# One signal instead of two from TensorE to VectorE for each quad of a pairwise interaction

## The diff under test

TensorE raises `t_filled` once behind all matmuls of a quad's transform, and VectorE waits for it once, ahead of the first half. `reduced` is raised only behind the quads in `SIGNALS`: the even ones and the last ones of a block of eight or of a chunk. Whoever waits for a quad's sum waits for the next signal at or behind it.

```diff
+SIGNALS = [at for at in range(TOTAL)
+           if at % 2 == 0 or at % QUADS % PER_KT == PER_KT - 1 or at % QUADS == QUADS - 1]
+
+
+def summed_by(at):
+
+    return next(k for k, signal in enumerate(SIGNALS) if signal >= at) + 1
...
-                wait(sp, reduced, (t - 1) * QUADS + PER_KT * (KT - 1) + 1)
+                if t > 0:
+                    sp.wait_ge(reduced, summed_by((t - 1) * QUADS + PER_KT * (KT - 1)))
...
-                act.wait_ge(reduced, t * QUADS + min((kt + 1) * PER_KT, QUADS))
+                act.wait_ge(reduced, summed_by(t * QUADS + min((kt + 1) * PER_KT, QUADS) - 1))
...
-                wait(dve, reduced, at - PROD_SLOTS + 1)
+                if at >= PROD_SLOTS:
+                    dve.wait_ge(reduced, summed_by(at - PROD_SLOTS))
+                dve.wait_ge(t_filled, at + 1)
                 for half, banks in enumerate(halves_of(n)):
                     pair = (2 * at + half) % PAIR_BANKS
-                    dve.wait_ge(t_filled, 2 * at + half + 1)
...
-                    last.then_inc(t_filled, 1)
+                last.then_inc(t_filled, 1)
...
-                last.then_inc(reduced, 1)
+                if at in SIGNALS:
+                    last.then_inc(reduced, 1)
```

## What the kernel has to compute

```python
# 2048 rows, 40 fields of 32 values, looked up in 40 tables
e = stack([tbl_f[ids[:, f]] for f in range(40)], axis=1)
i, j = triu_indices(40, k=1)                       # 780 pairs
z = einsum('bke,kef,bkf->bk', e[:, i], W, e[:, j])
h = concatenate([z, dense_ctx], axis=1)            # 780 + 16
h = maximum(h @ W_top1 + b_top1, 0)                # 512
h = maximum(h @ W_top2 + b_top2, 0)                # 256
y = h @ W_top3
```

## Baseline

| what | us |
|---|---|
| median of 3 runs | 720.17 (719.4 to 721.11) |
| the profiled execution's own time | 718.61 |
| its span | 716.7 |
| TensorE matmuls busy | 644.1 (90%) |
| VectorE busy | 574.4 (80%) |
| GpSimd busy | 469.8 (66%) |
| ScalarE busy | 66.9 (9%) |

### Profiler output for the unedited kernel

One profiled execution on the slowest core, in us unless ns is written; L12 is line 12 of the kernel. 1 busy time (PEld: TensorE's weight loads), 2 busy tenths in 40 slices (PEclk: granted clock), 3 DMA queues, 4 the chain that ended last, 5 costly groups with the idle time before them and its releaser, 6 DMA issues.

```text
span 716.7 us, 10889 instructions
## 1 busy us (share of the span) xinstructions
PE 644.1 (90%) x4656; PEld 186.6 (26%) x4656; DVE 574.4 (80%) x569; ACT 66.9 (9%) x83; POOL 469.8 (66%) x487
## 2 busy tenths in 40 slices
PE   3696888888999999999989999999989999999998
PEld 1221222222223222232222222222222222222243
DVE  6687999999987878988987778987988888888700
ACT  5210010100000001011000010011000000000102
POOL 6777777777777777777777777777777777400000
PEclk9999899999999999999999999999999999999999
DMA  8930020110000002002000020000000000000000
GB/s 278 383 98 13 14 73 15 39 47 13 14 14 15 14 13 75 13 14 73 15 15 14 14 67 21 14 14 14 16 14 14 15 14 14 9 1 1 1 0 0
DMA packets 19143, 26.94 MB, mean 38 GB/s; under 512 B 8660, under 2 KB 16468, under 8 KB 17560
## 3 DMA queue, kind: packets, MB, share of 16 engines
q0 software_dynamic: 15360, 7.90, 6.3%
q1 hardware_dynamic: 3008, 16.00, 6.0%
q10 hardware_dynamic: 728, 2.37, 1.0%
HBM read 26.22 MB, written 0.01 MB: 37 GB/s over the span
## 4 chain that ended last, share of the span: by engine, by line
PE 60%; DVE 17%; POOL 14%; issue 7%; DMA 1%; ACT 1%; DVEq 0%; SPq 0%; POOLq 0%
PE tps L532 24%; PE mlp_ps L598 16%; DVE prods L508 15%; PE zps L554 14%; POOL rows L348 14%; PE tps L598 4%; DVE hot L454 2%; PE mlp_ps L581 2%; PE zps L541 0%; DMA base<-in_bases 0%; ACT zs L361 0%; DMA rows<-in_table,idx 0%; DVE eT L466 0%; ACT eT L394 0%; DVEq L202 0%
## 5 line engine op out<-in xcount | busy, mean ns | idle before, releaser
L348 POOL DMA_INDIRECT rows<-in_table,idx x480 | 469.1, 977 | 149.1 <-issue 145.7
L508 DVE TENSOR_TENSOR prods<-tps,eT 128x1024 f32<-128x1024 f32 (+1 forms) x440 | 495.3, 1168 | 87.1 <-PE tps L532 86.9
L532 PE MATMUL tps<-eT,weights 32*128 32x512 f32 x1680 | 243.0, 642 | 51.6 <-DVE prods L508 46.3
L554 PE MATMUL zps<-prods,select 128*32 128x512 f32 x1680 | 216.6, 603 | 4.3 <-ACT zs L361 2.9
L532 PEld LDWEIGHTS tps<-eT,weights 32*128 32x128 f32 x1680 | 66.8, 183 | 213.5 <-DVE prods L508 164.9
L598 PE MATMUL mlp_ps<-zs,w1s 128*128 128x512 f32 x182 | 89.0, 613 | 0.0
L554 PEld LDWEIGHTS zps<-prods,select 128*32 128x32 f32 x1680 | 38.4, 108 | 162.2 <-DVE prods L508 88.8
L581 PE MATMUL mlp_ps<-hot,parts 128*32 128x512 bf16 x960 | 65.1, 405 | 14.6 <-DVE hot L454 11.2
L454 DVE TENSOR_SCALAR hot<-ids,code 128x2048 bf16<-128x2048 int16 (+1 forms) x80 | 59.2, 775 | 0.8 <-DMA ids<-in_hot_ids 0.7
L598 PEld LDWEIGHTS mlp_ps<-zs,w1s 128*128 128x128 f32 x182 | 31.5, 189 | 54.0 <-issue 53.2
L581 PEld LDWEIGHTS mlp_ps<-hot,parts 128*32 128x32 bf16 x960 | 29.2, 102 | 59.7 <-issue 31.3
(11 more groups left out here) (26 smaller groups left out, 44.8 us busy)
## 6 DMA issues: line engine op xcount, KB each, us to landing
ids<-in_hot_ids SPq DMA_DIRECT2D x9, 1024.0 KB, 6.3
rows<-in_table,idx POOLq DMA_INDIRECT x480, 2.3
w1s<-in_w ACTq DMA_DIRECT2D x1, 1792.0 KB, 8.7
zs<-in_hot_table SPq DMA_DIRECT2D x3, 512.0 KB, 8.6
weights<-in_wt SPq DMA_DIRECT2D x1, 1088.0 KB, 16.0
zs<-in_hot_ids SPq DMA_DIRECT2D x1, 1024.0 KB
weights<-in_wt SPq DMA_DIRECT2D x1, 960.0 KB, 13.7
weights<-in_wt SPq DMA_DIRECT2D x1, 704.0 KB, 11.7
```

The lines of the kernel that those rows point to most:

```text
L348: pool.indirect_dma_start(rows[:, k % ROW_SLOTS, m * EMB:(m + 1) * EMB], None, table, bass.IndirectOffsetOnAxis(ap=idx[:, g, t, m:m + 1], ...
L508: last = dve.tensor_tensor(prods[:, at % PROD_SLOTS, r:to + 1, :], tps[:, pair, r % 2:to % 2 + 1, :], eT[:, (t * GROUPS + c) % ET_SLOTS, : ...
L532: last = pe.matmul(tps[:, (2 * at + half) % PAIR_BANKS, r % 2, :], weights[part, n, :], eT[part, slot, :], start=True, stop=True)
L554: last = pe.matmul(zps[EMB * r:EMB * (r + 1), :], select[:, off:off + EMB], prods[:, at % PROD_SLOTS, r, :], start=kt < KT - 1 and n == fi ...
```

## Expected

It took TensorE as the limit beside the top layers, elsewhere a TensorE-VectorE chain going round once in 5.45 us. Later products added 50 x 0.07 = 3.5 us, a little more with further waits, signals nothing: 723.5 us, range 718.5 to 728 us.

## On the chip

New time over old: 1.0026, so close to no change.

The changed kernel took 721.21 us, the median of 42 executions (717.82 to 722.57), against 719.13 us of the kernel before in 42 executions (716.26 to 722.19) on the same chips. The ratio is 1.0026, with a 95% interval of 1.0017 to 1.0034: slower by about 1.9 us; the two medians stand 2.1 us apart. The three executions of before that stood ahead of the forecast had a median of 720.17 us, 1.0 us above the one of 42.

The account below looks back on a forecast made before the run.

Parts of the forecast that it names:

- The signals cost TensorE nothing: Transforms and sums on TensorE: removing 212 mid-transform signals and nearly half behind sums gains nothing; otherwise up to 9 us back.
- The coarser signal of the sums delays nobody: Sums on the path: no delay, since TensorE reaches the next even transform only behind the even sum.
- In TensorE's limit the delay is absorbed: Beside the top layers, where TensorE is the limit: VectorE's later start on a transform's first product costs nothing.
- The second half lags the first by 0.07 us: Transform on TensorE: VectorE's first product waits about 0.07 us longer, estimated from weight-load starts; 0.15 us if matmuls spread more.
- Some 50 transforms on the chain pass it on: TensorE-VectorE chain: about 20 transforms between 120 and 420 us, some 50 in the whole, pass the delay to a product.
- the later products: VectorE's first products, started only when the transform's second half is out: 50 x 0.07 = 3.5 us, a little more.

## Afterwards

### Why the prediction was wrong in size

The main cause of the measured loss is that the first product of a quad has to wait for the whole transform. With the transform's two signals made one and nothing else changed the kernel took 721.85 us against 718.71 us; with only the sums' signal made coarser it took 718.74 us. The step of the prediction that failed is the size of this delay: it put the second half of a transform 0.07 us behind the first, and the product came 0.035 us later. Point by point:

- "The signals cost TensorE nothing": right. The next group starts 1.07 us after a transform with two signals and with one, and 1.85 or 1.86 us after two sums with a signal between them and without. (The prediction's 1.07 and 1.92 us for the sums are their durations in the trace, not the time to the next group; the conclusion doesn't change.) The Trainium skill, page "TensorE: Matmul & The Clock Gate", section "The cost: per-tile semaphore tail", says that signals of matmuls serialize at completion and that each adds 26.3 ns to the tail. By that, an estimate from the page, 92 fewer behind sums could give back 2.4 us. The runs show none of it: with those 92 gone, the 373 us between two of ScalarE's drains (its copies of finished sums), at 138 and at 511 us, changed by 0.04 us. As I read it, the page's figure is for a tail that somebody waits for, while here the next group streams on; no run here tests that reading.
- "The coarser signal of the sums delays nobody": right, by the same run.
- "In TensorE's limit the delay is absorbed": right. Between 387 and 412 us, where layer matmuls run beside the quads and TensorE is busy for 24.3 of the 25 us, the changed kernel's lag stays at 0.51 to 0.52 us.
- "The second half lags the first by 0.07 us": this is the term that was wrong. The product starts 1.28 us instead of 1.24 us after its transform, 0.035 us later. The spread of the weight loads' starts was taken for the spread of the ends; the two signals reach VectorE only half as far apart.
- "Some 50 transforms on the chain pass it on": not shown wrong. Behind 138 us the slow loss of the changed kernel is 0.55 us to 511 us and 0.53 us from 528 to 682 us; between the two, where its clock fell, the kernels with one and with two signals are 0.24 and 0.27 us apart in two pairs whose clock held (both kernels of a pair had two idle matmuls put in). That makes some 1.3 us. From the drain at 91 us to the one at 138 us the kernels with one signal and no fall of the clock there took 46.9 and 47.1 us, those with two 46.6 and 46.8 us, and 47.8 us in the one execution that waited 1.1 us for gathered rows: about 0.3 us more. The sum of 1.6 us, an estimate, is 0.035 us some 45 times. Over so few traces it may be off by a few tenths, and before 91 us it can't be read. Together the term is 1.3 to 1.6 us and not 3.5 us.
- Left out was the clock. In the profiled execution 1.79 us were lost between 511 and 528 us, most of them because TensorE fell to 1.2 GHz for most of 4 us after standing still for 1.25 us. The kernel before can have this fall too: a variant with its two signals lost 1.69 us in the same place, after a wait of 1.21 us. That TensorE spends more time at the lower clock with the single signal is seen in the mean granted clock: 0.9879 over the 44 executions of the changed kernel for which it is on record against 0.9889 over 58 of the kernel before on two chips, and 0.9872 over 12 with the transform's single signal alone. 0.001 of 719 us is 0.7 us of clock lost, an estimate of what it can cost.

So of the measured 2.1 us 1.3 to 1.6 us are later products, and the rest fits the 0.7 us of clock. The first share is read from traces: from 528 to 682 us all four kernels with the single signal lose 0.50 to 0.53 us against the 153.48 us of the kernel before, and the other three with two signals stay within 0.03 us of it. The second isn't pinned down. That 27 of 42 executions of the changed kernel lie above 720.8 us, and 5 of 42 of the kernel before, doesn't separate the two: 1.3 us of later products alone would lift 11 of those 42 above it. In the profiled executions without a filling at 512 us the clock fell there in two of three kernels with one signal and in one of three with two, and at about 99 us in two of four and one of four. Two idle matmuls put into the wait at 512 us left the changed kernel at 720.67 us against 718.61 us of the kernel before, no smaller a loss than without them. Whether 0.03 us more of idle time makes a fall likelier, and at which wait, stays open.

The forecast was also set against 720.17 us, a median of three that was 1 us high; against 719.13 us it said 4.4 us, and 2.1 us came. That the result lies inside the stated range of 718.5 to 728 us owes something to luck: the later products were half of what was summed, and the clock, which the sum doesn't have, made up a part of the difference.

### What to carry to other kernels

Where a consumer stands waiting for a group of matmuls, the price of one late signal is the distance between the ends of the halves, paid only as often as the chain goes through that wait: read it as start to start of producer and consumer, and count it in the stretches where the producer isn't itself the limit. Merging signals that nobody waits for moved nothing in either direction. And look for the clock before pricing hundredths of a microsecond: one stretch of under 4 us at the lower clock cost as much as 0.035 us some 45 times. Idle work that is put in to test such a fall has to be judged against the same kernel without it too: here the gap between the two filled kernels shrank to 1.3 us, while the loss against the unfilled kernel before stayed at 2.1 us.

### What the runs showed of the hardware

- Four matmuls of 32 rows (eight records) with one signal or with two take TensorE the same 1.07 us; the signal in the middle reaches VectorE 0.035 us ahead of the one at the end.
- TensorE fell from 2.4 to 1.2 GHz after waits of only 1.21 to 1.25 us, with matmuls on both sides of them, and not in every execution: of six profiled ones in which this wait wasn't filled it fell in three (1.21, 1.25 and 1.25 us) and held in three (1.22, 1.22 and 1.43 us). At about 99 us it fell behind waits of 1.77, 1.91 and 1.92 us, and held in five other executions behind 1.77 or 1.91 us. The length of the wait doesn't tell the two apart.
- The fall at 512 us made the 17 us around it 1.5 to 1.7 us longer (18.8 us against 17.3 us with the single signal, 18.73 us against 17.04 us with two).
